# Expert stage of a mixture-of-experts layer: 23 blocks in one straight line, paired 512-column products, low part of W2 on VectorE

## The edit

The loop of two passes becomes one straight line of 23 blocks in one program block, and its prologue is merged in. The DRAM buffers shrink to 23 blocks, and loads for blocks that don't exist are left out. In the second layer, the high part of the hidden slice is multiplied in one matmul of 512 columns by W2's high and low parts side by side, which leaves two half sums of 256 columns in the bank; the low part of the slice still takes a 256-column matmul. At eviction ScalarE copies the second half to SBUF (`keep_cross`) and VectorE adds it to the first (`keep_y`). The low part of W2 is subtracted on VectorE, at slices 4 and 6, and GpSimd has nothing to do in this stage.

```diff
-        BODY = 12
-        NBLK = -(-(2 * NB * P // BT + E - 1) // BODY) * BODY
+        NBLK = 2 * NB * P // BT + E - 1
...
+                HIGH_AT, X_AT, W2_AT, LOW_AT, LOW2_AT = (2, 3, 4, 5), (0, 1), (2, 4), (3, 5, 6, 7), (4, 6)
+                yb = sb("y_cross", [P, 2, TT, D], stack=st)
...
-                with nc.Fori(0, NBLK // BODY) as it:
...
-                        @block.gpsimd
-                        def _(pool):
-                            for k in range(BODY):
-                                for i in range(2):
-                                    w2_low(pool, k + 1, i, s["w2_hi"], 2 * k + i + 1, s["w2_lo"])
...
                             for t in range(TT):
-                                    for n, (a, c) in enumerate(PASSES):
-                                        ins = pe.matmul(PS[:, 3 + 2 * (k % 2) + t, 0:D], hs[:, u % RING, a, t * P:(t + 1) * P],
-                                                        w2s[:, k % 2, c, f, :], start=f == 0 and n == 0,
-                                                        stop=f == FT - 1 and n == 2)
+                                y = 3 + 2 * (k % 2) + t
+                                pe.matmul(PS[:, y, :], hs[:, u % RING, 0, t * P:(t + 1) * P], w2s[:, k % 2, :, f, :],
+                                          start=f == 0, stop=False)
+                                ins = pe.matmul(PS[:, y, 0:D], hs[:, u % RING, 1, t * P:(t + 1) * P], w2s[:, k % 2, 0, f, :],
+                                                start=False, stop=f == FT - 1)
                             ins.then_inc(s["used"], 1)
...
+                        def keep_cross(k):
+                            act.wait_ge(s["used"], (k + 1) * FT)
+                            if k >= 2:
+                                act.wait_ge(s["y_ready"], TT * (k - 1))
+                            y = 3 + 2 * (k % 2)
+                            act.activation(yb[:, k % 2], PS[:, y:y + TT, D:2 * D], ACT.Copy).then_inc(s["y_cross"], 1)
...
+                            if f in X_AT and k + 1 < NBLK:
+                                x_high(k + 1, X_AT.index(f))
+                            if f == 2 and k:
+                                keep_cross(k - 1)
...
+                        def keep_y(k):
+                            dve.wait_ge(s["y_cross"], k + 1)
+                            if k >= 2:
+                                dve.wait_ge(s[f"y_stored_{k % 2}"], 16 * (k // 2))
+                            for t in range(TT):
+                                dve.tensor_tensor(ys[:, k % 2, t, :], PS[:, 3 + 2 * (k % 2) + t, 0:D], yb[:, k % 2, t, :],
+                                                  ALU.add).then_inc(s["y_ready"], 1)
...
+                                if f in LOW2_AT:
+                                    n = LOW2_AT.index(f)
+                                    w2_low(dve, k + 1, n, s["w2_hi"], 2 * k + n + 1, s["w2_lo"])
...
-                                if f == 2 and k:
-                                    keep_y(k - 1)
...
+                            if f == 3 and k:
+                                keep_y(k - 1)
```

More of the change, by code:

```diff
@@ L97, in xattn_moe_kernel @@
         BT = 2 * P
-        BODY = 12
-        NBLK = -(-(2 * NB * P // BT + E - 1) // BODY) * BODY
-        sorted_in = nc.dram_tensor("sorted_in", ((NBLK + 2) * BT, D), F32).ap()
+        NBLK = 2 * NB * P // BT + E - 1
+        sorted_in = nc.dram_tensor("sorted_in", (NBLK * BT, D), F32).ap()
         sorted_out = nc.dram_tensor("sorted_out", (NBLK * BT, D), F32).ap()
         zeroed = keep.enter_context(nc.semaphore("zeroed"))
-        ZR = (NBLK + 2) * BT // P
+        ZR = NBLK * BT // P
         zeros = sb("zeros", [P, 1, D])
@@ L898, in xattn_moe_kernel @@
             slot = sb("slot", [P, 2, NB], U32, stack=est)
-            block_expert = sb("block_expert", [P, NBLK + 2], I32, stack=est)
+            block_expert = sb("block_expert", [P, NBLK], I32, stack=est)
             base = sb("base", [P, NB, D], stack=est)
@@ L969, in xattn_moe_kernel @@
                 beg = sb("first_row", [P, E], stack=st)
-                num = sb("block_number", [P, NBLK + 2], stack=st)
-                eb = sb("expert_of", [P, NBLK + 2], stack=st)
+                num = sb("block_number", [P, NBLK], stack=st)
+                eb = sb("expert_of", [P, NBLK], stack=st)
                 sl = sb("slot_terms", [P, 2, NB, E], stack=st)
@@ L1028, in _ @@
                     def _(pool):
-                        for j in range(NBLK + 2):
+                        for j in range(NBLK):
                             ins = pool.memset(num[:, j:j + 1], float(j))
@@ L1183, in xattn_moe_kernel, with loads_in @@
                 RING = 3
-                HIGH_AT, X_AT, W2_AT, LOW_AT = (2, 3, 4, 5), (0, 1), (2, 4), (3, 5, 6, 7)
+                HIGH_AT, X_AT, W2_AT, LOW_AT, LOW2_AT = (2, 3, 4, 5), (0, 1), (2, 4), (3, 5, 6, 7), (4, 6)
                 hid = sb("hid", [P, RING, BT], stack=st)
                 hs = sb("hid_s", [P, RING, 2, BT], F32R, stack=st)
-                ys = sb("sorted_y", [P, 2, BT // P, D], stack=st)
+                yb = sb("y_cross", [P, 2, TT, D], stack=st)
+                ys = sb("sorted_y", [P, 2, TT, D], stack=st)
+                UNITS = NBLK * FT
                 s, every = semaphores(st, "w_in_0 w_in_1 x_in_0 x_in_1 w1_hi w1_lo w2_hi w2_lo xT_ps x32_ready xT_hi xT_lo hid_ps hid_ready "
[L1191 to L1214, removed]
+                                          "hid_hi hid_lo used y_cross y_ready y_stored_0 y_stored_1")
+                def loads_in(k):
+                    return (k + 1) // 2
                 with nc.Block() as block:
@@ L1218, in _, with load_x, store @@
                     def _(sp):
[L1219 to L1238, removed]
-                with nc.Fori(0, NBLK // BODY) as it:
[L1241 to L1247, removed]
-                            for k in range(BODY):
-                                if k:
-                                    sp.wait_ge(s["xT_ps"], k)
-                                load_x(sp, it * BODY + k + 2, k % 2)
+                        def load_x(k):
+                            sp.dma_start(xs[:, k % 2], sorted_in[k * BT:(k + 1) * BT, :].rearrange("(t p) d -> p t d", p=P))\
+                                .then_inc(s[f"x_in_{k % 2}"], 16)
+                        def store(k):
+                            sp.wait_ge(s["y_ready"], TT * (k + 1))
+                            sp.dma_start(sorted_out[k * BT:(k + 1) * BT, :].rearrange("(t p) d -> p t d", p=P), ys[:, k % 2])\
+                                .then_inc(s[f"y_stored_{k % 2}"], 16)
+                        load_x(0)
+                        load_x(1)
+                        for k in range(NBLK):
+                            if k + 2 < NBLK:
+                                sp.wait_ge(s["xT_ps"], k + 1)
+                                load_x(k + 2)
                                 if k:
@@ L1257, in _ @@
                                     sp.wait_ge(s["w2_lo"], 2 * k)
-                                load_weights(sp, expert_of(sp, it * BODY + k + 2), k + 2, s[f"w_in_{k % 2}"])
-                                if k:
[L1260 to L1266, removed]
@@ L1268, in _ @@
-                        @block.gpsimd
-                        def _(pool):
-                            for k in range(BODY):
-                                for i in range(2):
-                                    w2_low(pool, k + 1, i, s["w2_hi"], 2 * k + i + 1, s["w2_lo"])
[L1274 to L1279, removed]
-                                    pe.wait_ge(s["w1_lo"], 4 * k - 2)
[L1281 to L1295, removed]
-                                    for n, (a, c) in enumerate(PASSES):
-                                        ins = pe.matmul(PS[:, 3 + 2 * (k % 2) + t, 0:D], hs[:, u % RING, a, t * P:(t + 1) * P],
-                                                        w2s[:, k % 2, c, f, :], start=f == 0 and n == 0,
-                                                        stop=f == FT - 1 and n == 2)
[L1300 to L1312, removed]
@@ L1314, in _ @@
-                        @block.scalar
-                        def _(act):
-                            def next_x(k, c):
-                                act.wait_ge(s["xT_ps"], k)
-                                if k >= 2:
-                                    act.wait_ge(s["xT_lo"], DC * (k - 2) + c + 1)
-                                    act.wait_ge(s["hid_ps"], (k - 1) * FT)
-                                x_high(act, k, c, DC * (k - 1) + c + 1)
-                            for u in range(BODY * FT):
-                                k, f = u // FT, u % FT
-                                act.wait_ge(s["hid_ps"], u + 1)
-                                if u >= RING:
-                                    act.wait_ge(s["hid_lo"], u - RING + 1)
-                                act.activation(hid[:, u % RING, :], PS[:, u % RING, 0:BT], ACT.Relu,
```

(148 more changed lines are left out.)

## The program it belongs to

```python
logits = h @ gate_w + gate_b
topv, topi = jax.lax.top_k(logits, 2)
gw = jax.nn.softmax(topv, axis=-1)
ew = jnp.sum(jax.nn.one_hot(topi, 8) * gw[..., None], axis=1)
hid = jax.nn.relu(jnp.einsum('td,edf->etf', h, W1) + b1[:, None, :])   # 256 -> 1024
out_e = jnp.einsum('etf,efd->etd', hid, W2) + b2[:, None, :]           # 1024 -> 256
moe = jnp.einsum('etd,te->td', out_e, ew)
```

## Baseline

| | before |
|---|---|
| median of 3 runs | 1373.62 us (1369.32 to 1378.03) |
| profiled execution, its span | 1372.8 us |
| expert loop within it | first transpose at 949.5 us, last block's rows copied out by about 1323 us |
| PE / DVE / ACT / POOL busy, whole span | 1017.6 / 764.8 / 570.9 / 278.3 us |
| DVE groups of the loop, busy (count, mean) | low hidden 84.1 us (192, 438 ns); low W1 120.4 us (100, 1206 ns); low rows 59.3 us (50, 1187 ns); high W2 34.1 us (50, 684 ns); copy of the results 18.0 us (48, 417 ns) |
| ACT groups of the loop | ReLU 89.6 us (192, 467 ns); high hidden 80.2 us (192, 418 ns); high W1 61.3 us (100, 615 ns); rows 27.5 + 20.9 us (50 each, 550 and 418 ns) |
| POOL, low W2 | 117.5 us (48, 2447 ns) |
| PE, matmuls of both layers of the experts | 173.1 + 173.6 us (1152 each) |

### One profiled run, no edit

How to read it: one execution, slowest core, us unless ns; L and a number is a source line. 1 busy time by engine, 2 the same in 40 slices (tenths; PEclk the granted TensorE clock), 3 DMA queues, 4 the chain that set the end, 5 groups by cost and what they waited for, 6 DMA issues and landing times. The chain is left out here.

```text
span 1372.8 us, 16785 instructions
## 1 busy us (share of the span) xinstructions
PE 1017.6 (74%) x5825; PEld 770.4 (56%) x5825; DVE 764.8 (56%) x1454; ACT 570.9 (42%) x1141; POOL 278.3 (20%) x256
## 2 busy tenths in 40 slices
PE   3887997868996868896858992641888886888840
PEld 3774434765434765435755432621888886788830
DVE  4535743445723536723546814460887884887853
ACT  2222453323462323452323551111767764767730
POOL 3201002100004010004010001073332331333336
PEclk8997678998668979668989677555999998999985
DMA  5002000011000010005100004053555643545534
GB/s 153 1 4 76 2 1 31 0 44 35 1 1 31 0 63 16 1 0 191 40 16 0 2 2 138 1 199 97 183 167 170 211 150 121 195 154 199 186 114 146
DMA packets 86789, 107.83 MB, mean 79 GB/s; under 512 B 11130, under 2 KB 75590, under 8 KB 86726
## 3 DMA queue, kind: packets, MB, share of 16 engines
q1 hardware_dynamic: 79816, 98.21, 21.4%
q0 software_dynamic: 3072, 8.39, 1.9%
q10 hardware_dynamic: 3838, 0.42, 0.3%
HBM read 83.04 MB, written 23.59 MB: 78 GB/s over the span
## 5 line engine op out<-in xcount | busy, mean ns | idle before, releaser
L131 PE MATMUL banks<-sorted_x_t,w_s 128*128 128x256 f32 x1152 | 173.1, 287 | 35.8 <-issue 31.2
L1297 PE MATMUL banks<-w_s,hid_s 128*128 128x256 f32 x1152 | 173.6, 287 | 33.1 <-DVE hid_s L1355 33.1
L810 ACT ACTIVATE s_probs<-banks 128x512 f32<-128x512 f32 x256 | 137.0, 611 | 132.0 <-PE banks L743 131.6
L861 DVE TENSOR_REDUCE s_max_rows<-banks 128x1 f32<-128x512 f32 x256 | 162.0, 680 | 49.9 <-PE banks L704 48.4
L131 PEld LDWEIGHTS banks<-sorted_x_t,w_s 128*128 128x128 f32 x1152 | 152.5, 192 | 40.6 <-issue 40.6
L1297 PEld LDWEIGHTS banks<-w_s,hid_s 128*128 128x128 f32 x1152 | 150.7, 190 | 38.8 <-DVE hid_s L1355 38.8
L941 POOL TENSOR_TENSOR w_s<-w_raw,w_s 128x1024 fp32r<-128x1024 f32 x48 | 117.5, 2447 | 261.3 <-DVE w_s L937 261.3
L704 PE MATMUL banks<-k_stack,q_stack 48*128 48x512 f32 x256 | 127.4, 604 | 16.8 <-DVE s_max_rows L861 12.4
L1355 DVE TENSOR_TENSOR hid_s<-hid,hid_s 128x256 fp32r<-128x256 f32 x192 | 84.1, 438 | 83.7 <-ACT hid_s L1333 83.6
L1328 ACT ACTIVATE hid<-banks,b_now 128x256 f32<-128x256 f32 x192 | 89.6, 467 | 94.6 <-PE banks L131 94.5
L743 PE MATMUL banks<-q_stack,k_stack 50*128 50x512 f32 x256 | 119.0, 616 | 4.7 <-ACT s_probs L810 4.1
(11 more groups left out here) (183 smaller groups left out, 1377.8 us busy)
## 6 DMA issues: line engine op xcount, KB each, us to landing
w_raw<-in_L_ffn_W_dram SPq DMA_DIRECT2D x52, 1024.0 KB, 7.0
sorted_in<-zeros SPq DMA_DIRECT2D x1, 6656.0 KB, 22.3
sorted_x<-sorted_in SPq DMA_DIRECT2D x26, 256.0 KB, 4.4
ctx<-in_ctx_dram SPq DMA_DIRECT2D x4, 1536.0 KB
sorted_out<-sorted_y SPq DMA_DIRECT2D x24, 256.0 KB, 4.4
x_tokens<-in_x_dram SPq DMA_DIRECT2D x4, 512.0 KB
x_residual<-in_x_dram SPq DMA_DIRECT2D x4, 512.0 KB, 3.4
x_rows<-x SPq DMA_DIRECT2D x4, 512.0 KB, 3.4
```

The source lines that it names most:

```text
L131: ins = pe.matmul(out_ap, lhsT(a, k), rhs(b, k), start=first and n == 0, stop=last and n == 3 * k_chunks - 1)
L810: act.activation(pb[:, u % pe_ring, j % 4, :], bank(3 + j % 3), ACT.Exp, scale=SSCALE)\
L861: dve.tensor_reduce(mx[:, qt, h:h + 1], bank(i % 3), AX, ALU.max).then_inc(s["s_max"], 1)
L1297: ins = pe.matmul(PS[:, 3 + 2 * (k % 2) + t, 0:D], hs[:, u % RING, a, t * P:(t + 1) * P], w2s[:, k % 2, c, f, :], start=f == 0 and n == 0, ...
```

## Forecast, written ahead of the run

TensorE, VectorE and ScalarE nearly level, with 0.9 us of waits, were to give a 12.5 us period. 47 us from 23 blocks, 14.6 us for the 24th and some 15 us for break and entry, together 77 us: 1297 us (1278 to 1322).

## Measured

New time over old: 0.9436, so faster.

The changed kernel takes 1296.22 us (median of 4 runs, 1292.41 to 1300.75) against 1374.0 us before: a ratio of 0.9436, 95% interval 0.9415 to 0.9456, or 78 us less. The profiled execution has a span of 1290.7 us against 1372.8 us. The expert stage now runs from 948.1 us (first transposes) to about 1239.5 us (last products), 291 us in place of 372 us.

A forecast was written before the change was run, and what follows sets the result against it.

The forecast's parts named there:

- The main cause: VectorE, per block: a subtraction of 0.68 us takes 2.88 us while GpSimd subtracts for W2; waits of 2.8 us come from this.
- each term of the sum: Whole kernel: 47 us from 23 blocks, 14.6 us for the 24th block, some 15 us for break and entry; together 77 us.
- make the low hidden slices come late: VectorE: low hidden slices queue behind the subtraction held to 2.88 us and come late; part of 2.8 us of waits per block.
- the held subtraction ends only when GpSimd's does: VectorE beside GpSimd's W2 subtraction: one taking 0.68 us otherwise takes 2.88 us, ending only when GpSimd's ends.
- 0.9 us were waits: Block of the changed kernel: 0.9 us allowed for waits over TensorE's about 11.6 us, a period of 12.5 us.
- three engines being nearly level: Per block: TensorE about 11.6 us, VectorE 11.5 us or less by overlap, ScalarE an estimated 11.6 us.
- at most 0.2 us was forecast: Second layer's paired products: TensorE's columns stay as they are, and at most some 0.2 us of issue is saved.
- ScalarE's total: ScalarE per block: 11.65 us plus one copy of about 0.6 us; by its starts an estimated 11.6 us.
- 2.06 us forecast: Expert stage: each of 23 blocks loses 2.06 us, from 14.56 to 12.5 us, 47 us in all.
- the 24th block: Expert stage: the straight line drops the 24th block, saving 14.6 us.
- the break and the entry: Between the passes: 8.6 us of break and about 5 us of slow restart go, with 2 us at entry, some 15 us.
- The strongest way to a slower kernel: ScalarE and VectorE, almost full, wait for each other at eviction and weight pieces: period 16.6 us, about 1390 us; slower 0.01.

## Review

### Why the prediction was right

The forecast was 1297 us (1278 to 1322); the kernel took 1296.2 us against 1374.0 us. The main cause was named rightly, and each term of the sum came out near. But the waits that remain in a block had another cause than the one given, and that their size came out is in part luck.

**The main cause.** The kernel became faster because GpSimd no longer works beside VectorE in the expert stage. Before, a VectorE subtraction of 0.68 us took 2.88 us while GpSimd's subtraction for W2 was running. Moving that subtraction to VectorE alone, with the old loop and the old products, brought the kernel from 1373.2 us (the kernel before, measured beside this run) to 1313.5 us, 60 of the 78 us. Putting it back on GpSimd in the changed kernel cost 54 us (1349.7 us). Idle work of the same size on GpSimd, which nobody waits for, raised the changed kernel from 1296.2 to 1394.7 us (one run). So running beside VectorE is enough to cost the time; no handing over of a result is needed. The Trainium skill has this rule in "SBUF — State Buffer", section "Who interferes with whom": a VectorE instruction with two inputs in SBUF contends with a GpSimd instruction that reads SBUF, and the one that starts later waits for the other to end. The traces agree, both ways: in the run with the idle work a 0.42 us subtraction that started 0.39 us behind GpSimd's took 2.27 us and ended 0.28 us after it, and GpSimd's 2.38 us instruction took 3.19 us when it began 0.22 us behind VectorE's.

**How the held subtractions reached TensorE.** The prediction said that they make the low hidden slices come late. That is one of two ways; the rows of the kernel before show both:

```profile
1064.79 2.38 POOL L941 TENSOR_TENSOR w_s<-w_raw,w_s 128x1024 fp32r<-128x1024 f32 x1 [7.46 <-DVE w_s L937]
1065.29 2.16 DVE L1209 TENSOR_TENSOR sorted_x_t<-sorted_x_t 128x256 fp32r<-128x256 f32 x1
1067.38 0.41 DVE L1355 TENSOR_TENSOR hid_s<-hid,hid_s 128x256 fp32r<-128x256 f32 x1
1067.85 0.99 PE L1297 MATMUL banks<-w_s,hid_s 128*128 128x256 f32 x6 [1.36 <-DVE hid_s L1355]
...
1072.57 0.94 PE L131 MATMUL banks<-sorted_x_t,w_s 128*128 128x256 f32 x6 [0.90 <-issue]
```

First the low part of the rows is held, the low hidden slice comes behind it, and TensorE waits 1.36 us. Then the low part of W1 is held (the subtraction of 2.88 us, from 1069.59 to 1072.47), and TensorE waits 0.90 us for that itself: these matmuls are the next block's first, for which the code asks for this piece, and they start 0.10 us after it ends. The prediction also said that the held subtraction ends only when GpSimd's does; it ended 0.55 us after it.

**The waits that remain.** The prediction let a block fall from 14.56 to 12.5 us, of which 0.9 us were waits, put down to three engines being nearly level. The block measured 12.46 us, with 0.87 us above TensorE's own work. But the 0.9 us was an allowance and not worked out, and the reason given for it does not hold. With W2's subtractions on VectorE and nothing else changed the block took 11.84 us, 0.13 us above TensorE's own 11.71 us: VectorE's 2.4 us of new work made almost no wait. The waits came with the pairing. It shortens a slice by about 0.016 us, 0.13 us per block where at most 0.2 us was forecast, but it brings ScalarE's copy of the second half sum, 0.58 us ahead of slice 3's ReLU. The copy makes VectorE 0.55 us late just before the slice where it has most to do, and TensorE then waits 0.4 us in every block. The prediction counted the copy in ScalarE's total and gave it no price of its own. With the pairing undone the kernel took 1282.3 us at 12.00 us per block; with the pairing kept and only the copy left out (VectorE adds zeros, so the result lacks that half sum), 1283.9 us at 11.98 us; with copy and addition kept but moved to slices 6 and 7, 1280.5 us at 11.78 us. So the pairing as built costs 14 us, and the last of these runs shows that the engines are not too full: the same work, placed elsewhere, waits almost nowhere. ScalarE's durations add up to 12.0 us per block of the changed kernel, more than those 11.78 us; neighbouring instructions of an engine overlap, so such sums overstate how full it is.

Put together: 2.72 us won per block by the move, less about 0.46 us for the pairing with its copy and about 0.16 us that remains between 11.84 and 12.00 us, makes 2.10 us, against 2.06 us forecast. The 0.16 us fits VectorE's eviction, which the change moved from slice 2 to slice 3, before the crowded slice; that was not run by itself.

**The straight line.** The forecast was 14.6 us for the 24th block and about 15 us for the break and the entry. In the kernel before, three successive distances of the weight loads across the break are 20.88, 22.41 and 14.82 us, 58.1 us where three blocks take 43.7 us: the break cost 14.5 us, against 13.6 us forecast (8.6 us of standing and 5 us of slow restart). Part of the slow restart is the clock: after the 8.60 us in which TensorE stood, six matmuls took 1.65 us in place of 0.87 us, and the granted clock was 0.81 from 1142 to 1160 us, so that TensorE ran at the lower of its two levels (1.2 and 2.4 GHz) for a part of it; before the break, from 1100 to 1132 us, it was 1.00. In the changed kernel it was 1.00 from 970 to 1240 us. The stage as a whole, from its first transposes to its last products, shrank by 81 us; less 23 x 2.10 us, the block and the break, some 4 us remain for entry and end, where 2 us were forecast. These last microseconds are uncertain: the profiled executions lie 82.1 us apart and the medians 77.8 us, since the profiled execution of the changed kernel is the fastest of its four, 3.8 us below their median.

**The other side.** The strongest way to a slower kernel was that ScalarE and VectorE, both full, wait for each other until a block takes 16.6 us. Something of that kind happened, by 0.46 us per block and not by 4. Blocks of 15.0 us and more were seen only with GpSimd at work.

### What to carry to other kernels

When VectorE and GpSimd both make two-input subtractions in SBUF, count GpSimd's time as VectorE's: here a job of 2 x 2.45 us on GpSimd cost more than the 2 x 1.22 us that VectorE needed for it. Look in the timeline for VectorE instructions of one form with two very different lengths, the long one of which ends a few tenths of a microsecond after a GpSimd instruction. And put an eviction where its engine has slack within the block: by sums of work the copy of 0.58 us fitted, but in a pipeline with three buffers its place, with that of the addition, decided 16 us.

### What the runs showed of the hardware that was not expected

- Joining two 256-column fp32r matmuls with the same stationary operand into one of 512 columns saved only 0.016 us per slice of twelve matmuls (1.42 to 1.405 us), although it drops two of twelve weight loads. In the rows the weight loads run beside the matmuls (0.78 us of loads, beginning 0.12 us before 0.87 us of matmuls), which fits; it was not tested further.
- When an instruction of GpSimd starts matters beside how long it is: with GpSimd back at the same work in the changed kernel the block took 15.02 us in place of 14.56 us. The two subtractions were about as long (2.49 us, against 2.38 and 2.51 us), but started 5.05 us apart in place of 4.62 us, and TensorE's second wait of the block grew from 0.9 to 1.4 us.
- VectorE's held instructions are recorded as long instructions, not as idle time: the low part of W1 shows a mean of 1206 ns with GpSimd beside it and 689 ns without. A sum of busy times counts the waiting as work.
